# A two-layer graph network between its layers: one row of the maximum through PSUM, a third of the ReLUs on VectorE

**Profiler page.** One profiled execution on the slowest core, in us unless ns is written; L12 is line 12 of the kernel. 1 busy time (PEld: TensorE's weight loads), 2 busy tenths in 40 slices (PEclk: granted clock), 3 DMA queues, 4 the chain that ended last, 5 costly groups with the idle time before them and its releaser, 6 DMA issues. The chain is left out here.

```text
span 4618.2 us, 55762 instructions
## 1 busy us (share of the span) xinstructions
PE 3421.4 (74%) x14280; PEld 2068.0 (45%) x14280; DVE 2575.8 (56%) x5760; ACT 1213.0 (26%) x3313; POOL 3300.6 (71%) x3435
## 2 busy tenths in 40 slices
PE   1288888888898999999677666666666666666654
PEld 0144444444444444444565444444444444444443
DVE  8788887878666666666564333333333333333338
ACT  7211111111222222222364222222222222222224
POOL 0177777777777777777675777777777777777766
PEclk9999999999999999999898888888888888889875
DMA  4177777776777777777686555555555555555544
GB/s 129 55 253 254 268 257 252 269 261 252 260 262 265 262 265 265 263 263 260 212 246 186 163 163 159 159 162 158 163 157 163 161 159 158 163 159 161 160 119 138
DMA packets 377090, 933.10 MB, mean 202 GB/s; under 512 B 87166, under 2 KB 155558, under 8 KB 326728
## 3 DMA queue, kind: packets, MB, share of 16 engines
q1 hardware_dynamic: 199192, 562.76, 33.7%
q0 software_dynamic: 118784, 263.15, 21.5%
q10 hardware_dynamic: 58800, 103.64, 6.2%
HBM read 389.92 MB, written 539.28 MB: 201 GB/s over the span
## 5 line engine op out<-in xcount | busy, mean ns | idle before, releaser
L987 POOL DMA_INDIRECT e_rows<-h_dram,index x1564 | 1521.4, 973 | 666.9 <-issue 476.4
L1299 POOL DMA_INDIRECT e_rows<-message_dram,index x1548 | 1462.1, 945 | 500.0 <-issue 471.7
L1036 DVE SCALAR_TENSOR_TENSOR e_best<-e_best,mask,e_z 128x512 f32<-128x512 f32 x1564 | 1168.5, 747 | 520.1 <-PE e_z L1072 421.0
L1072 PE MATMUL e_z<-fc_w,e_hT 128*128 128x512 f32 x3128 | 1441.3, 602 | 0.6 <-DVE e_best L1036 0.6
L1406 DVE SCALAR_TENSOR_TENSOR e_total<-e_total,mask,e_message 128x128 f32<-128x128 f32 x1564 | 544.0, 348 | 1317.8 <-ACT e_message L1376 1260.8
L1346 PE MATMUL e_z<-e_rows,ident_wide 128*128 128x512 f32 x750 | 512.4, 771 | 620.2 <-DMA e_rows<-message_dram,index 619.6
L1072 PEld LDWEIGHTS e_z<-fc_w,e_hT 128*128 128x128 f32 x3128 | 572.3, 194 | 562.7 <-issue 480.9
L1108 ACT COPY e_hT<-e_turned 128x512 f32<-128x512 f32 x391 | 229.1, 586 | 1668.5 <-PE e_turned L1064 1645.8
L1349 PEld LDWEIGHTS e_z<-wm_attr,e_attrT 128*128 128x128 f32 x3128 | 512.8, 234 | 237.4 <-issue 237.4
L1376 ACT ACTIVATE e_message<-e_z 128x512 f32<-128x512 f32 x391 | 227.6, 582 | 1272.4 <-PE e_z L1349 1248.9
L1349 PE MATMUL e_z<-wm_attr,e_attrT 128*128 128x128 f32 x3128 | 509.3, 317 | 0.0
(11 more groups left out here) (184 smaller groups left out, 2293.1 us busy)
## 6 DMA issues: line engine op xcount, KB each, us to landing
best_dram<-e_best SPq DMA_DIRECT2D x391, 1024.0 KB
result_dram<-e_total ACTq DMA_DIRECT2D x391, 256.0 KB
e_attr<-in_edge_attr_dram SPq DMA_DIRECT2D x391, 224.0 KB
side_sync_rows<-message_dram SPq DMA_DIRECT2D x2048, 0.5 KB
e_rows<-h_dram,index POOLq DMA_INDIRECT x1564
e_rows<-message_dram,index POOLq DMA_INDIRECT x1548
e_attr<-in_edge_attr_dram SPq DMA_DIRECT2D x391, 30.0 KB
h_dram<-h SPq DMA_DIRECT2D x14, 448.0 KB
```

Source lines behind the costliest of these rows:

```text
L987: pool.indirect_dma_start(rows[:, ch, j, :], None, mem.h_dram, bass.IndirectOffsetOnAxis(mem.index[edges.n][:, c + j:c + j + 1], 0)).then_ ...
L1036: dve.scalar_tensor_tensor(best[:, ch, j, :], state, mem.mask[edges.n][:, c + j:c + j + 1], z[j][:], ALU.add, ALU.max).then_inc(scanned, 1)
L1072: pe.matmul(z[j][:], hT[:, k, j, :], mem.fc_w[:], start=True, stop=True).then_inc(z_ready[j], 1)
L1299: pool.indirect_dma_start(rows[:, ch, j, :], None, mem.message_dram, bass.IndirectOffsetOnAxis(mem.index[BY_DST][:, c:c + 1], 0)).then_inc ...
```

**Starting point.**

| What | us |
|---|---|
| Measured time, median | 4618.56 |
| The profiled execution, its span | 4619.99, 4618.2 |
| First and last gather of the stage start at | 2229.3, 2490.3 |
| First and last ReLU of the stage start at (ScalarE) | 2236.0, 2501.5 |
| From 2300 to 2360: TensorE, VectorE, ScalarE, GpSimd busy | 46.81, 37.67, 36.49, 46.60 |
| Addition for h_beta, 25 times | 16.7 in all, 0.668 mean |
| Copy of 128x512 by ScalarE (hT; mean over the stage) | 0.577 |
| Copy of 128x512 by ScalarE (e_hT, layer 0; mean) | 0.586 |
| GpSimd waited for a free row buffer in the stage | 0.3 |

**Task.**

```python
h = relu(layernorm(x))
nb = relu(h[dst] @ fc_w + fc_b)                       # layer 0, hidden size 512
agg = maximum(segment_max(nb, src, nodes), 0)
x = x + concat([h, agg]) @ weights_matrix
h = relu(layernorm(x))                                # layer 1
msg = relu(concat([h[src], edge_attr]) @ W_msg + b_msg)
mean = segment_sum(msg, dst, nodes) / maximum(counts, 1)
u = concat([h, mean]) @ W_upd + b_upd
x = x + relu(layernorm(u) * gamma + beta + h)
```

**Patch.** ScalarE copies the first gathered row of a tile into one PSUM bank (other), and VectorE takes the maximum of that bank and the second row, which receives the result. Each of the two gathers of a tile has a semaphore of its own. In tiles 2, 5, 8, ... VectorE does the four ReLUs with the bias, straight from the bank of turned rows, at the head of its turn and ahead of the maximum two tiles on; the other tiles stay with ScalarE. The turned h has one PSUM bank in place of two, which makes room for the new bank.

```diff
--- before.py
+++ after.py
@@ -1456,11 +1456,12 @@
         merged, h_ready, h_turned, hT_ready, h_beta_made, product_ready, parts_ready = (
             sem(x) for x in ("merged", "h_ready", "h_turned", "hT_ready", "h_beta_made", "product_ready",
                              "parts_ready"))
-        best_turned, agg_ready, y_ready, y_added = (
-            sem(x) for x in ("best_turned", "agg_ready", "y_ready", "y_added"))
+        copied, best_turned, y_ready, y_added = (
+            sem(x) for x in ("copied", "best_turned", "y_ready", "y_added"))
+        agg_ready = {False: sem("agg_by_scalar"), True: sem("agg_by_vector")}
         measured, moments_made, rooted, inverted, shifted = (
             sem(x) for x in ("measured", "moments_made", "rooted", "inverted", "shifted"))
-        landed = [sem(f"landed{t}") for t in range(BATCH)]
+        landed, first_landed = ([sem(f"{x}{t}") for t in range(BATCH)] for x in ("landed", "first_landed"))
         message_stored, own_stored = ([sem(f"{x}{k}") for k in range(2)] for x in ("message_stored", "own_stored"))
         rows = sb("rows", [P, BATCH, 2, H])
         agg = sb("agg", [P, 2, C, P])
@@ -1469,12 +1470,22 @@
         root, inverse, shift = (sb(x, [P, 2, W]) for x in ("root", "inverse", "shift"))
         best_bank = [ctx.enter_context(nc.psum_tensor(f"between_best{q}", [P, C, P], F32)) for q in range(2)]
         y_bank = [ctx.enter_context(nc.psum_tensor(f"between_y{q}", [P, 512], F32)) for q in range(2)]
-        turned = [ctx.enter_context(nc.psum_tensor(f"between_turned{k}", [P, W, P], F32)) for k in range(2)]
+        turned = ctx.enter_context(nc.psum_tensor("between_turned", [P, W, P], F32))
+        other = ctx.enter_context(nc.psum_tensor("between_other", [P, H], F32))
         product = ctx.enter_context(nc.psum_tensor("between_product", [P, W, 2, D], F32))
         block = ctx.enter_context(nc.Block())
 
         def x_of(tile, tiles=1):
             return mem.x[:, tile * D:(tile + tiles) * D]
+
+        def by_vector(tile):
+
+            return tile % 3 == 2
+
+        def wait_agg(eng, tile):
+
+            mine = by_vector(tile)
+            eng.wait_ge(agg_ready[mine], C * sum(by_vector(t) == mine for t in range(tile + 1)))
 
         @block.gpsimd
         def _(pool):
@@ -1484,14 +1495,22 @@
                 for n in range(2):
                     pool.indirect_dma_start(rows[:, t, n, :], None, mem.best_dram[n],
                                             bass.IndirectOffsetOnAxis(mem.last[n][:, tile:tile + 1], 0)
-                                            ).then_inc(landed[t], 16)
+                                            ).then_inc((first_landed, landed)[n][t], 16)
 
         @block.vector
         def _(dve):
             def merge(tile):
                 t = tile % BATCH
-                dve.wait_ge(landed[t], (tile // BATCH + 1) * 32)
-                dve.tensor_tensor(rows[:, t, 0, :], rows[:, t, 0, :], rows[:, t, 1, :], ALU.max).then_inc(merged, 1)
+                dve.wait_ge(landed[t], (tile // BATCH + 1) * 16)
+                dve.wait_ge(copied, tile + 1)
+                dve.tensor_tensor(rows[:, t, 1, :], rows[:, t, 1, :], other[:], ALU.max).then_inc(merged, 1)
+
+            def rectify(tile):
+                dve.wait_ge(best_turned, tile + 1)
+                reach(dve, y_ready, tile - 1)
+                for c in range(C):
+                    dve.tensor_scalar(agg[:, tile % 2, c, :], best_bank[tile % 2][:, c, :], mem.fc_b[:, c:c + 1], 0.0,
+                                      ALU.add, ALU.max).then_inc(agg_ready[True], 1)
 
             def update(tile):
                 dve.wait_ge(y_ready, tile + 1)
@@ -1505,6 +1524,8 @@
             merge(1)
             of_tile = {first + t: (b, t) for b, (first, size) in enumerate(batches) for t in range(size)}
             for tile in range(until):
+                if tile < s.tiles and by_vector(tile):
+                    rectify(tile)
                 if tile + 2 < s.tiles:
                     merge(tile + 2)
                 for b, first, size in lagging(tile, 2):
@@ -1541,22 +1562,33 @@
 
         @block.scalar
         def _(act):
+            def copy_first(tile):
+
+                t = tile % BATCH
+                act.wait_ge(first_landed[t], (tile // BATCH + 1) * 16)
+                reach(act, merged, tile)
+                act.copy(other[:], rows[:, t, 0, :]).then_inc(copied, 1)
+
             def normalise(b, first, some):
                 for t in some:
                     act.activation(h[:, b % 2, t, :], x_of(first + t), ACT.Relu, bias=shift[:, b % 2, t:t + 1],
                                    scale=inverse[:, b % 2, t:t + 1]).then_inc(h_ready, 1)
 
+            copy_first(0)
+            copy_first(1)
             for tile in range(until):
+                if tile + 2 < s.tiles:
+                    copy_first(tile + 2)
                 for b, first, size in lagging(tile, 2):
                     act.wait_ge(moments_made, first + size)
                     act.activation(root[:, b % 2, 0:size], moments[:, b % 2, 0:size, 1], ACT.Sqrt,
                                    bias=mem.eps[:, 0:1]).then_inc(rooted, 1)
-                if tile < s.tiles:
+                if tile < s.tiles and not by_vector(tile):
                     act.wait_ge(best_turned, tile + 1)
                     reach(act, y_ready, tile - 1)
                     for c in range(C):
                         act.activation(agg[:, tile % 2, c, :], best_bank[tile % 2][:, c, :], ACT.Relu,
-                                       bias=mem.fc_b[:, c:c + 1]).then_inc(agg_ready, 1)
+                                       bias=mem.fc_b[:, c:c + 1]).then_inc(agg_ready[False], 1)
                 for b, first, size in lagging(tile, 2):
                     act.wait_ge(shifted, b + 1)
                     reach(act, h_beta_made, b - 1)
@@ -1567,20 +1599,21 @@
                 for b, first, size in lagging(tile, 4):
                     act.wait_ge(h_turned, b + 1)
                     reach(act, product_ready, b - 1)
-                    act.copy(hT[:, b % 2, 0:size], turned[b % 2][:, 0:size]).then_inc(hT_ready, 1)
+                    act.copy(hT[:, b % 2, 0:size], turned[:, 0:size]).then_inc(hT_ready, 1)
 
         @block.tensor
         def _(pe):
             def turn_best(tile):
                 pe.wait_ge(merged, tile + 1)
-                reach(pe, agg_ready, (tile - 1) * C)
+                if tile >= 2:
+                    wait_agg(pe, tile - 2)
                 for c in range(C):
-                    turn = pe.transpose(best_bank[tile % 2][:, c, :], rows[:, tile % BATCH, 0, c * P:(c + 1) * P],
+                    turn = pe.transpose(best_bank[tile % 2][:, c, :], rows[:, tile % BATCH, 1, c * P:(c + 1) * P],
                                         mem.ident)
                 turn.then_inc(best_turned, 1)
 
             def project(tile):
-                pe.wait_ge(agg_ready, (tile + 1) * C)
+                wait_agg(pe, tile)
                 reach(pe, y_added, tile - 1)
                 for c in range(C):
                     mm = pe.matmul(y_bank[tile % 2][:, 0:D], agg[:, tile % 2, c, :], mem.w_agg[:, c, :],
@@ -1602,9 +1635,9 @@
                     mm.then_inc(product_ready, 1)
                 for b, first, size in lagging(tile, 4):
                     pe.wait_ge(h_ready, first + size)
-                    reach(pe, hT_ready, b - 1)
+                    reach(pe, hT_ready, b)
                     for t in range(size):
-                        turn = pe.transpose(turned[b % 2][:, t, :], h[:, b % 2, t, :], mem.ident)
+                        turn = pe.transpose(turned[:, t, :], h[:, b % 2, t, :], mem.ident)
                     turn.then_inc(h_turned, 1)
 
         @block.sync
```

**After the run.** New time over old: 1.0109, so slower.

The changed kernel takes 4666.36 us (median of 4 runs, 4663.18 to 4680.07) against 4618.34 us: ratio 1.0109, 95% interval 1.0094 to 1.0123. It is 48 us slower. The profiled execution was the slowest of the four, 4680.07 us, its span 4678.2 us.

The account below looks back on a forecast made before the run. GpSimd's gathers were taken to bound the stage between the layers. Unstretched maxima would save 13 us, the consumers' pace would give part back, about 9 us would remain: 4609.5 us, range 4597 to 4624 us.

Parts of the forecast that it names:

- the ReLUs on VectorE: Between the layers: VectorE takes 128 ReLUs, at most 37 us on about 183 us of work, in series with addition and projection.
- the gathers are stretched by maxima of two SBUF rows, and a PSUM operand ends it: Between the layers: with one operand of the maximum in PSUM, gathers fall from 1.034 to about 0.97 us each.
- that nothing of the stretch remained: Stage between the layers: only the maxima's 13 us of stretch was to vanish; the h_beta additions' share would stay.
- the excess of 16.5 us: Gathers between the layers: total stretch of 196 gathers, 1.034 against 0.95 us each, from VectorE operations reading two SBUF tensors.
- that the gathers set the pace and the consumers had slack: Between the layers: GpSimd's 196 gathers, about 262 us, bound the stage at 2.67 us per tile while the consumers keep up.
- the gain of 13 us: Gathers between the layers: the maxima's share of the stretch, expected to vanish, with about 9 us remaining after give-back.
- pricing the copies as a sum: ScalarE between the layers: 98 copies add 58 us, ReLUs moved away take off 48 us, 10 us more.
- The rival: Between the layers: consumers reach 2.8 us per tile, row buffers fill, about 13 us lost, 4632 us; chance of slower 0.17.

**Why the prediction was wrong.**

**The main cause.** The change is 48 us slower because the copies of the first rows stand in ScalarE's fixed order ahead of ReLUs that TensorE's projections wait for. With the copies alone, all ReLUs left on ScalarE, the kernel took 4658.6 us, 38 us over the kernel before. With the same 98 copies moved behind the ReLUs in three tiles of four it took 4623.2 us, ratio 1.0002 (0.9992 to 1.0012) to the kernel before: all but a few of the 38 us were their place in the order, with the wait for their one bank that came with it, and not their 58 us of work. The serial path through ReLU, projection and addition went from 10.68 to 12.56 us for four tiles while the copies stood ahead. The third of the ReLUs on VectorE brings the other 8 to 10 us.

**Right: the gathers are stretched by maxima of two SBUF rows, and a PSUM operand ends it.** The mean gather fell from 1034 to 946 ns and the longest from 1468 to 987 ns; GpSimd's busy time fell from 202.6 to 185.3 us. The Trainium skill's page "SBUF — State Buffer", in its section "Who interferes with whom", says that a VectorE instruction with at most one SBUF input, outside the modes with two ports, does not contend with GpSimd. By that rule the gathers should run undisturbed under the new maximum, and the trace agrees: 48 of them began while one ran and took 945 ns in the mean, 962 at most.

**Luck: that nothing of the stretch remained.** The prediction shared the excess of 16.5 us among maxima and h_beta additions, which read two SBUF tensors as well, and let only the 13 us of the maxima vanish; 17.3 us vanished. What counts in the trace is which operation runs when a gather begins. In the kernel before, all 52 gathers of over 1.0 us began while a maximum or an h_beta addition ran; 46 that met one only later took 0.99 us at most. The h_beta additions still read two SBUF tensors, but in the profiled execution after the change no gather began during one. Here is one of each, before and after:

```profile
2368.46 0.67 DVE L1530 TENSOR_TENSOR h_beta<-between_h,beta 128x512 f32<-128x512 f32 x1
...
2368.65 1.30 POOL L1485 DMA_INDIRECT between_rows<-best_dram,last  x1 [0.30 <-issue]
```

```profile
2423.21 0.95 POOL L1496 DMA_INDIRECT between_rows<-best_dram,last  x1 [0.30 <-issue]
2423.24 0.69 DVE L1551 TENSOR_TENSOR h_beta<-between_h,beta 128x512 f32<-128x512 f32 x1
```

With all copies but the first left out, seven gathers did begin during one, and took 1.04 to 1.11 us.

**Wrong: that the gathers set the pace and the consumers had slack.** This step failed first, and with it the gain of 13 us. (The consumers are VectorE, TensorE and ScalarE, which take the gathered rows on to x.) The prediction read it from GpSimd's missing waits and from the last ReLUs, 11 us after the last gather. Both hold equally when two cycles are the same length, and they were: four tiles took the consumers 10.68 to 10.83 us, eight gathers 10.7 us, and from 2300 to 2480 us VectorE waited only 1.7 us for rows. Setting the gathers free with no copies and no moved ReLUs, the first rows left out of the maximum, brought eight gathers to 10.0 us and left four tiles of the consumers at 10.68; the time was 0.9991 (0.9981 to 1.0001) of that before, where 13 us, 0.3%, had been forecast for this term. The Trainium skill's page "Perfetto Trace Analysis", section "Identifying the Most-Contended Engine", advises to improve the engine with the highest occupancy first, and not to go by the matmuls' busy time for TensorE but by MFU (its arithmetic against the peak) and its weight loads' busy time. Between 2300 and 2360 us GpSimd was busy 46.60 of 60 us, TensorE's weight loads 40.53, VectorE 37.67 and ScalarE 36.49, so by busy time GpSimd comes first; here relieving it gave no gain that could be measured, and the measurement decides.

**Wrong: pricing the copies as a sum.** This step failed too, and it made the loss. The prediction set 58 us of copies against 48 us of ReLUs taken off ScalarE, 10 us more on an engine with idle time, and put the consumers at 2.5 to 2.6 us per tile. With the copies alone they took 3.1 us (12.56 us for four tiles), and the kernel lost 38 us. ScalarE's idle time was its waits for the norm and for the turned h, and work put behind such a wait and ahead of the ReLUs isn't hidden by it. The one bank for the copies adds to it: in that run's timeline a copy waited 0.47 us in each batch until VectorE had read the row before. The sum itself was off as well: the ReLUs overlap on ScalarE, 392 of them with a mean of 378 ns kept it busy for 112.0 us, and 264 of them 74.8 us. So 37 us went and 58 us came, 21 us more and not 10.

**Half right: the ReLUs on VectorE.** It was forecast that they stand in series with the addition before and the projection behind, and that consumers might come to 2.5 to 2.6 us per tile, at worst 2.8 us and 13 us lost. Without any copies they cost 24 us (4644.3 against 4620.4 us), although ScalarE lost 37 us of work. The room on VectorE was there: its work in the stage was 165 us before, less than the 183 us that the prediction counted. What was missed is the queue: moved ahead of VectorE's moments and its additions for the batch they cost 11 us (4632.7 against 4621.6 us). In the whole change they add 8 us to the copies' 4658.6 us, no relief. Whether the copies behind the ReLUs and a third of the ReLUs early on VectorE would together beat the kernel before was not measured, nor was a second bank for the copies.

**The rival had the right side and the wrong size.** It was that serial ReLUs and copies bring the consumers to 2.8 us per tile, so that GpSimd waits for row buffers and 13 us are lost. Full row buffers and a waiting GpSimd did come, 73.1 us of waits; the loss was 48 us, since the copies alone already brought a tile to 3.1 us.

**What to carry to other kernels.**

An engine that never waits doesn't show that the others have slack: look at whether the followers wait for it, and measure their own cycle, from one recurring instruction to the next, best with that engine relieved. Price work added to an engine of fixed order by what it is put in front of; the same copies cost 38 us ahead of the ReLUs and nothing clear of noise behind them. Work moved to an engine with idle time waits behind that engine's own queue first.

**What was not expected of the hardware.**

TensorE's clock fell in the stage after the change. These are the stretches from 2390 to 2430 us, before and then after (busy us of TensorE, its weight loads, VectorE, ScalarE, GpSimd; granted clock, DMA share, GB/s):

```profile
2390.00:2430.00 40.00, 31.78 (x223) 27.21 (x221) 24.32 (x75) 25.39 (x87) 30.70 (x31) 1.00 0.82 246
```

```profile
2390.00:2430.00 40.00, 29.31 (x180) 25.17 (x180) 23.43 (x76) 21.10 (x60) 21.86 (x24) 0.87 0.65 194
```

The granted clock was 1.00 before and 0.87 after, a mixture of 2.4 and 1.2 GHz. In the timeline after, the projections that started at 2403.88 us, behind a wait of 2.31 us, took 1.16 us, and the next, behind one more wait of 0.65 us, took 2.08 us; at 2416.09 us the matmuls were fast again. What in TensorE's waits brings the fall isn't shown: with the copies alone it waited about as long for ReLUs, 92.1 us against 95.2 in the stage, and the clock stayed at 1.00 from 2270 to 2510 us. There the projections' matmuls had a mean of 291 ns over the stage, after the whole change 306 ns: 784 x 15 ns is 12 us of TensorE's time. This is an estimate of the clock's price on the projections in that profiled execution, 4680.07 us against the median of 4666.36; how much of it lengthened the stage isn't shown.
